# A decoder layer on eight cores: the input in two halves, and routing weights applied ahead of the up projection

## The chip, the cores and the metric

The kernel runs on the eight cores of one Trainium2 chip, two cores for each of four sequences. Each core handles every second output position of its sequence (375 or 374 kept of 384 computed). No core talks to another. The metric is the device time of the slowest core, in microseconds (us).

## The reference

An input of 4 x 750 x 64 goes through a convolution whose taps are turned by learned phases, a linear attention with decay, and a decoder layer with softmax attention and a mixture of eight experts of which two are taken for each token:

```
w_eff = cos(phases) * w_real - sin(phases) * w_imag        # 64 x 64 x 16 taps
h = conv1d(x, w_eff)                                       # 4 x 735 x 64
h = h + linear_attention(layernorm(h), decay 0.99)
z = layernorm(h)
x3 = z + wo(attention(rmsnorm(z, ln1_w)))                  # 4 heads of 16, 2 key heads, causal
flat = rmsnorm(x3, ln2_w)
probs = softmax(flat @ router_w.T);  tp, ti = top_k(probs, 2);  tp = tp / (sum(tp) + 1e-9)
for e in range(8):
    out += weights[:, e:e+1] * ((silu(flat @ w1[e].T) * (flat @ w3[e].T)) @ w2[e].T)   # hidden size 170
result = h + (x3 + out)
```

All of it is float32.

## The kernel before

The program is written out by hand for each engine, as one stream with semaphores. A core keeps features on partitions and tokens along the free dimension. For the convolution and the linear attention both parities of a sequence are held, one on partitions 0 to 63 (OWN) and one on 64 to 127 (OTHER), 384 columns each; from the softmax attention's queries on only its own 368 columns (USED) count, in three tiles of 128, 128 and 112 tokens, taken in the order 2, 0, 1.

**Front.** SP loads the phases, all of x in one transfer (L302), the third group of taps (L303), norm_t, the bias and q_decay_t; ScalarE's queue loads the first two groups of taps (L360). TensorE runs 11 filler matmuls (L785) meanwhile. VectorE reduces the phases, ScalarE takes their sine (L363) and loads its next table (L364), and VectorE scales the taps in four groups of two pairs: two multiplications (L556) and a subtraction (L560) for each, into w_conv. The convolution (L797) is 8 pairs of taps on two halves of 192 columns; a pair on a half is two matmuls, one for each parity, and each float32 matmul shows as two passes. Its order is written by hand: pairs 0 and 1 of both halves, then the rest of half 0, then the rest of half 1 with the centring (L806) and variance (L811) of half 0 between. ScalarE copies each finished half to h (L369); with the first, SP issues the load of attn_t (L308).

**Middle.** Linear attention, second norm, projections, scores, softmax and the product with v. The change leaves it as it is, but for a GpSimd memset.

**Routing.** For each tile: TensorE projects y_n by wo (L1084), VectorE adds x2 to give x3 (L688), ScalarE squares (L459), TensorE averages (L1090), ScalarE takes logarithm (L444) and power (L449), VectorE multiplies to give flat (L694), ScalarE copies flat to partitions 64 to 127 (L494). Two matmuls add the means and base (L1111, L1113) to bank 1, where the result gathers. Then TensorE makes the logits from flat (L1118); VectorE finds the two best (L729, L735) and works out their weights (L731 to L752), with an exponential on ScalarE (L496), which then loads its silu table (L497). TensorE transposes the weights (L1178), and ScalarE copies them to weights_t (L508).

**Feed-forward.** The 8 x 170 hidden rows are stacked into 11 blocks of 128. Block m: TensorE computes gate (rows 0 to 63 of the array) and up (rows 64 to 127) together (L1137), ScalarE takes silu (L514), VectorE multiplies (L721) into hid. The routing weight of each hidden row is spread over 128 partitions by a matmul with of_expert (L1159), copied by ScalarE to route for eight blocks (L502), and multiplied into hid by VectorE (L764) or GpSimd (L355). Then TensorE projects down (L1169), even blocks to partitions 0 to 63 of bank 1 and odd ones to 64 to 127. Four blocks run ahead of the spreads. ScalarE copies the odd sum (L518), VectorE adds the even one (L775), and SP stores (L314).

Of the kernel before, what the change touches and what calls it, by code (L numbers as in the profile page):

```python
# [15 lines left out]
B, S_IN, C, TAPS = 4, 750, 64, 16  # L16
# [6 lines left out]
XW = W + PAIRS  # L23
CHUNK = 64
# [11 lines left out]
NM = (NE * HID + 127) // 128  # L36
MP = NM * 128
ALPHA = float(np.float32(0.99))
# [3 lines left out]
IDLE = {"start": 11, "sq2": 0, "xn2": 0, "rot": 0, "stacks": 4, "yn": 0, "x3": 1, "flat": 1}  # L42
# [6 lines left out]
OUT_COLS = [("average_own", C), ("wo", C), ("den_sel", 128), ("router", NE), ("expert", NE), ("of_expert", MP)]  # L49
# [15 lines left out]
def audio_tower(nc, x, conv_c, norm_c, bias_row, q_decay, attn_c, out_c, w13, w2, out):  # L65
# [3 lines left out]
    with ExitStack() as ctx:  # L69
# [7 lines left out]
        x_in = sb("x_in", [128, 2, XW])  # L77
# [41 lines left out]
        mean_rows = sb("mean_rows", [128, W])  # L119
# [18 lines left out]
        x3 = sb("x3", [64, USED])  # L138
        sq3 = sb("sq3", [64, USED])
        rs3 = sb("rs3", [64, USED])  # L140
        flat = sb("flat", [128, W])
        base = sb("base", [64, USED])
# [6 lines left out]
        route = sb("route", [128, 8, USED])  # L149
        weight_parts = sb("weight_parts", [128, TILES, 128], f32r)  # L150
        weights_t = sb("weights_t", [64, USED], f32r)
        of_expert = sb("of_expert", [64, MP], f32r)
        total, share = sb("total", [128, TILES]), sb("share", [128, TILES])
        silu = sb("silu", [128, 3, USED])
# [6 lines left out]
        def bank(n, m=None):  # L161
# [3 lines left out]
        x_loaded = sem("x_loaded")  # L165
# [36 lines left out]
        flat_copied, of_expert_made = sem("flat_copied"), sem("of_expert_made")  # L202
        logits_done, logits_ready, exps_ready, top_step, weights_ready, weights_t_done, weights_t_ready = (
            sem(n) for n in ("logits_done", "logits_ready", "exps_ready", "top_step", "weights_ready",
                             "weights_t_done", "weights_t_ready"))
        up_done, silu_ready, hid_ready, spread_w_done, weighted, weighted_pool, route_ready, odd_done, even_done, odd_ready, out_ready = (
            sem(n) for n in ("up_done", "silu_ready", "hid_ready", "spread_w_done", "weighted", "weighted_pool", "route_ready", "odd_done",
# [6 lines left out]
        POOL_MADE, CONSTS_MADE, TRIG_STEPS = 7, 7, 6  # L214
# [47 lines left out]
        DEN_BANK, WO_BANK, MS_BANK = (3, 4, 2), (6, 7, 5), (3, 2, 0)  # L262
# [9 lines left out]
        BY_POOL = (0, 2, 4, 5, 6, 7)  # L272

        LAG = 4
        RING = 5

        ITEM_BANK = [2 + n for n in range(RING + 1)] + [2 + n % RING for n in range(2 * NM - RING - 1)]

        COPIED = 8
        WEIGHT_BANK = (0, 7) * (COPIED // 2) + tuple(ITEM_BANK[2 * NM - LAG:2 * NM - 1])  # L280

        def gate_bank(m):
            return ITEM_BANK[2 * m]

        def up_bank(m):
            return ITEM_BANK[2 * m + 1]
# [12 lines left out]
        def _(sp):  # L299
            at = columns(CONV_COLS)  # L300
            sp.dma_start(part["phase"], conv_c[:, at["phase"]]).then_inc(phase_in, 16)
            sp.dma_start(x_in[:].rearrange("p s t -> p (s t)"), x).then_inc(x_loaded, 16)  # L302
            sp.dma_start(conv_t[:, taps_at(2)], conv_c[:, taps_at(2)]).then_inc(taps_in[2], 16)  # L303
            sp.dma_start(norm_t[:], norm_c).then_inc(norm_in, 16)
# [13 lines left out]
        def _(pool):  # L318
# [8 lines left out]
            nc.gpsimd.memset(mean_rows[:], 0.0).then_inc(pool_made, 1)  # L327
            nc.gpsimd.memset(flat[OWN, USED:], 0.0).then_inc(pool_made, 1)
# [20 lines left out]
            pool.wait_ge(x3_ready, TILES)  # L349
            nc.gpsimd.tensor_tensor(base[:], cent2[:, 0:USED], x3[:], ALU.add).then_inc(base_ready, 1)  # L350

            for m in BY_POOL:
                pool.wait_ge(route_ready, m + 1)
                pool.wait_ge(hid_ready, m + 1)
                nc.gpsimd.tensor_tensor(hid[:, m], hid[:, m], route[:, m], ALU.mult).then_inc(weighted_pool, 1)  # L355

        @block.scalar
        def _(act):
# [145 lines left out]
            for m in range(NM):  # L504
# [4 lines left out]
                if LAG <= m < LAG + COPIED:  # L509
                    take_weights(m - LAG)  # L510
# [827 lines left out]
```

## Time and profile before

| what | value |
|---|---|
| median of three runs | 75.64 us (75.48 to 75.71) |
| the profiled execution's own time | 75.61 us |
| its span (slowest core, core 6) | 73.8 us |
| spans of the eight cores | 71.3 to 73.8 us |
| busy on core 6: PE, DVE, ACT, POOL | 64.0, 40.0, 37.0, 14.1 us |

The span runs from a core's first to its last instruction; the time holds some start and end around it. PE is TensorE, PEld its weight loads, DVE VectorE, ACT ScalarE, POOL GpSimd, SPq and ACTq the queues that issue transfers. A float32 matmul is two records of PE, and two or four matmuls on separate parts of the array may run together; the trace shows a record's length with its way through the array, so times between the starts of records tell more than their lengths.

### The profile page before, as it was taken

How to read it: one execution, taken by the hardware profiler on the slowest of the kernel's cores; microseconds unless marked ns; L12 is line 12 of the kernel's file. 1: busy time of each engine (PE TensorE's matmuls, PEld its weight loads, DVE VectorE, ACT ScalarE, POOL GpSimd, SP SyncE). 2: the span in 40 equal slices, each digit the busy share in tenths (PEclk: the TensorE clock that was granted, in tenths of full speed). 3: DMA queues.
4: the chain of work that ended last, by engine and by line, in shares of the span. 5: the costliest groups of instructions: out<-in, count | busy, mean ns of one | idle time of the engine just before them, and what ended most of it. 6: DMA issues, size and time to landing. Idle time of an engine off the chain costs nothing.

```text
span 73.8 us, 1362 instructions; the slowest of 8 cores (71.3 to 73.8 us)
## 1 busy us (share of the span) xinstructions
PE 64.0 (87%) x511; PEld 40.7 (55%) x513; DVE 40.0 (54%) x113; ACT 37.0 (50%) x86; POOL 14.1 (19%) x31
## 2 busy tenths in 40 slices
PE   3971999999999999987989999996799699999900
PEld 1321777556787748843656776663355367464400
DVE  4650894016563004989999941053338956957420
ACT  1580001256350279289226848738747879773020
POOL 6400000000004970000122200000500016669000
PEclk9999559999999999999999999999999999999995
DMA  0968500780007990000000000000000000000002
GB/s 1 139 184 253 199 0 0 185 366 9 0 0 240 397 395 29 0 4 4 0 0 0 0 9 0 0 0 0 0 0 0 0 0 9 0 0 0 0 0 51
DMA packets 1608, 4.57 MB, mean 62 GB/s; under 512 B 321, under 2 KB 642, under 8 KB 1602
## 3 DMA queue, kind: packets, MB, share of 16 engines
q1 hardware_dynamic: 1314, 4.22, 18.4%
q10 hardware_dynamic: 288, 0.26, 1.4%
q8 instruction: 4, 0.07, 0.3%
q14 instruction: 2, 0.02, 0.1%
HBM read 4.39 MB, written 0.09 MB: 61 GB/s over the span
## 4 chain that ended last, share of the span: by engine, by line
PE 67%; DVE 14%; DMA 8%; ACT 5%; issue 2%; SPq 1%; DVEq 0%; ACTq 0%
PE psum L797 9%; DMA x_in<-in_x 8%; PE psum L1137 7%; PE psum L1169 5%; DVE neg_max L663 5%; PE psum L1005 5%; PE psum L1022 4%; PE psum L1159 3%; DVE k_t L652 3%; PE psum L831 2%; PE psum L840 2%; PE psum L940 2%; PE psum L852 2%; PE psum L1008 2%; PE psum L806 2%
## 5 line engine op out<-in xcount | busy, mean ns | idle before, releaser
L797 PE MATMUL psum<-x_in,w_conv 128*64 128x192 f32 x64 | 7.6, 398 | 2.0 <-DMA x_in<-in_x 2.0
L1137 PE MATMUL psum<-flat,w_t 64*128 64x368 f32 x44 | 8.8, 492 | 0.0
L474 ACT ACTIVATE probs<-psum 128x768 f32<-128x768 f32 x8 | 6.2, 809 | 3.7 <-PE psum L1005 2.0
L797 PEld LDWEIGHTS psum<-x_in,w_conv 128*64 128x64 f32 x64 | 5.4, 167 | 4.1 <-DMA x_in<-in_x 2.5
L355 POOL TENSOR_TENSOR hid<-hid,route 128x368 f32<-128x368 f32 x6 | 5.7, 964 | 9.4 <-ACT route L502 9.3
L721 DVE TENSOR_TENSOR hid<-psum,silu 128x368 f32<-128x368 f32 x11 | 5.8, 538 | 2.7 <-ACT silu L514 2.5
L663 DVE TENSOR_REDUCE neg_max<-psum 128x1 f32<-128x768 f32 (+2 forms) x8 | 7.1, 951 | 0.1
L785 PE MATMUL psum<-idle 128*128 128x512 bf16 x15 | 5.1, 488 | 1.4 <-DVE idle L522 1.2
L1005 PE MATMUL psum<-q_t,k_t 128*128 128x256 f32 (+1 forms) x20 | 5.1, 360 | 0.3 <-DVE neg_max L663 0.3
L324 POOL MEMSET q_t<- 64x1536 f32 x1 | 1.4, 1372 | 20.6 <-DVE p_lin L587 20.6
L514 ACT ACTIVATE silu<-psum 128x368 f32<-128x368 f32 x11 | 5.0, 477 | 0.5 <-PE psum L1137 0.5
L1159 PE MATMUL psum<-weights_t,of_expert 64*128 64x368 f32 x11 | 5.3, 507 | 0.0
L977 PE MATMUL psum<-k_t,q_t 128*128 128x512 f32 (+1 forms) x16 | 4.8, 402 | 0.5 <-DVE k_t L652 0.5
L1137 PEld LDWEIGHTS psum<-flat,w_t 64*128 64x128 f32 x44 | 4.6, 185 | 1.0 <-issue 0.2
L1169 PE MATMUL psum<-hid,w_t 128*64 128x368 f32 (+1 forms) x24 | 4.2, 459 | 0.0
L502 ACT ACTIVATE route<-psum 128x368 f32<-128x368 f32 x8 | 3.8, 473 | 0.7 <-PE psum L1159 0.7
L369 ACT ACTIVATE h<-psum 128x192 f32<-128x192 f32 x2 | 0.7, 330 | 6.8 <-PE psum L797 6.8
L785 PEld LDWEIGHTS psum<-idle 128*128 128x128 bf16 x17 | 1.8, 116 | 3.9 <-issue 2.2
L1005 PEld LDWEIGHTS psum<-q_t,k_t 128*128 128x128 f32 x20 | 3.4, 194 | 0.9 <-issue 0.6
L977 PEld LDWEIGHTS psum<-k_t,q_t 128*128 128x128 f32 x16 | 2.8, 195 | 1.3 <-issue 0.7
L556 DVE TENSOR_TENSOR conv_t<-conv_t 128x128 f32<-128x128 f32 x8 | 2.0, 287 | 2.7 <-DMA conv_t<-in_conv_c 2.3
L629 DVE SCALAR_TENSOR_TENSOR xn<-psum,attn_t,rsn 128x192 f32<-128x192 f32 x2 | 0.8, 418 | 4.7 <-ACT rsn L402 4.7
(163 smaller groups left out, 120.0 us busy)
## 6 DMA issues: line engine op xcount, KB each, us to landing
attn_t<-in_attn_c SPq DMA_DIRECT2D x1, 993.0 KB, 4.9
out_t<-in_out_c SPq DMA_DIRECT2D x1, 840.0 KB, 5.8
w_t<-in_w SPq DMA_DIRECT2D x1, 704.0 KB, 7.1
x_in<-in_x SPq DMA_DIRECT2D x1, 392.0 KB, 5.9
w_t<-in_w SPq DMA_DIRECT2D x1, 352.0 KB, 7.5
norm_t<-in_norm_c SPq DMA_DIRECT2D x1, 292.0 KB, 7.4
conv_t<-in_conv_c ACTq DMA_DIRECT2D x2, 128.0 KB, 4.4
conv_t<-in_conv_c SPq DMA_DIRECT2D x1, 256.0 KB, 6.6
```

The lines of the kernel that those rows point to most:

```text
L355: nc.gpsimd.tensor_tensor(hid[:, m], hid[:, m], route[:, m], ALU.mult).then_inc(weighted_pool, 1)
L474: nc.scalar.activation(probs[:, some, g], bank(first, first + 2).rearrange("p a t -> p (a t)")[:, 0:768], ACT.Exp).then_inc(probs_ready, 1)
L514: nc.scalar.activation(silu[:, m % 3], bank(gate_bank(m))[:, 0:USED], ACT.Silu).then_inc(silu_ready, 1)
L663: nc.vector.tensor_reduce(neg_max[:, i, heads[0]:heads[-1] + 1], src.rearrange("p (h t) -> p h t", t=w), AX.X, ALU.max, negate=True).then_ ...
L721: nc.vector.tensor_tensor(hid[:, m], bank(up_bank(m))[:, 0:USED], silu[:, m % 3], ALU.mult)\
L785: nc.tensor.matmul(bank(n), idle[:, 0:128], idle[:], start=True, stop=True)
L797: last = nc.tensor.matmul(bank(n)[SIDES[s], 0:HALF], w_conv[:, j, :], x_in[:, s, HALF * n + j:HALF * n + j + HALF], start=(j == 0), stop=( ...
L977: nc.tensor.matmul(place, q_t[:, hh, 128 * i:128 * i + 128], keys, start=True, stop=not diag)
L1005: last = nc.tensor.matmul(place, k_t[:, g, m, s, :], q_t[:, 2 * g:2 * g + 2, t0:t0 + w], start=True, stop=not diag)
L1137: last = nc.tensor.matmul(bank(place)[:, 0:USED], w13_t[SIDES[k], 128 * m:128 * m + 128], flat[SIDES[k], 0:USED], start=True, stop=True)
L1159: nc.tensor.matmul(bank(WEIGHT_BANK[m])[:, 0:USED], of_expert[:, 128 * m:128 * m + 128], weights_t[:], start=True, stop=True).then_inc(spr ...
L1169: done = nc.tensor.matmul(bank(1)[side, some], w2_t[:, m, :], hid[:, m, some], start=(m == 1), stop=last)
```

## The change

It changes three places. In the front x comes as two transfers, with the third tap group between, the convolution finishes half 0 before it begins half 1, and each pair of taps is scaled by ScalarE (real part) and by one VectorE operation (imaginary part, with the sign turned in the phase). In the routing the projections of tiles 1 and 2 are added to x2 in PSUM, logits come from x3 with ln2_w folded into the router, and the token's norm factor (rs_tok, from a matmul of squares by token) multiplies them afterwards. In the feed-forward stage the weights are spread over the 64 features of each expert, two experts to a matmul, and multiply flat to give `routed`, the input of the up projection. Each expert has three parts of 64 hidden rows, the last padded; that makes 12 blocks in 6 jobs of two. Gates take an even expert's rows from partitions 0 to 63 and an odd one's from 64 to 127, ups the other way round. Jobs 2 and 5 hold parts of two experts in each block, as four 64x64 matmuls. Gates of jobs 0 to 2 are made in two pieces, the 112 tokens of tile 2 first.

```diff
+            sp.dma_start(x_in[0][:].rearrange("p s t -> p (s t)"), x_first).then_inc(x_loaded[0], 16)
             sp.dma_start(conv_t[:, taps_at(2)], conv_c[:, taps_at(2)]).then_inc(taps_in[2], 16)
+            sp.dma_start(x_in[1][:].rearrange("p s t -> p (s t)"), x_second).then_inc(x_loaded[1], 16)
...
+            def scale_real(n):
+                act.wait_ge(taps_in[min(n, 2)], 16)
+                for j in range(2):
+                    pair = 2 * n + j
+                    nc.scalar.activation(taps[:, n, 0, j], taps[:, n, 0, j], ACT.Copy, scale=trig[:, 0, pair:pair + 1])\
+                      .then_inc(real_scaled, 1)
+            scale_real(0)
             nc.scalar.preload_act_table_set("natural_log_exp_and_others")
+            for n in range(1, PAIRS // 2):
+                scale_real(n)
...
-                for k in range(2):
-                    nc.vector.tensor_tensor(taps[:, n, k], taps[:, n, k],
-                                            trig[:, k, pairs].unsqueeze(2).broadcast_to([128, 2, C]), ALU.mult)\
-                nc.vector.tensor_tensor(w_conv[:, pairs], taps[:, n, 0], taps[:, n, 1], ALU.subtract)\
+                    v.wait_ge(real_scaled, pair + 1)
+                    nc.vector.scalar_tensor_tensor(out=w_conv[:, pair], in0=taps[:, n, 1, j], scalar=trig[:, 1, pair:pair + 1],
+                                                   in1=taps[:, n, 0, j], op0=ALU.mult, op1=ALU.add).then_inc(conv_w, 1)
...
-            convolve(0, range(0, 2))
+            convolve(0, range(PAIRS))
             convolve(1, range(0, 2))
-            convolve(0, range(2, PAIRS))
-            convolve(1, range(2, 4))
             center(0)
-            convolve(1, range(4, 6))
+            convolve(1, range(2, 5))
             variance(0)
-            convolve(1, range(6, PAIRS))
+            convolve(1, range(5, PAIRS))
...
             log_ms(2)
+            copy_flat(0)
             inverse_root(1)
             inverse_root(2)
+            act.wait_ge(tok_done, TILES)
+            nc.scalar.activation(rs_tok[:], bank(TOK_BANK)[:, 0:TILES], ACT.Ln, bias=eps[:, 2:3]).then_inc(ln_tok_done, 1)
+            nc.scalar.activation(rs_tok[:], rs_tok[:], ACT.Exp, scale=-0.5).then_inc(rs_tok_ready, 1)
+            copy_flat(1)
+            copy_flat(2)
...
+            def route(p):
+                v.wait_ge(spread_w_done, p + 1)
+                v.wait_ge(flat_copied, TILES)
+                nc.vector.tensor_tensor(routed[:, p], bank(SPREAD_BANK[p])[:, 0:USED], flat[:], ALU.mult).then_inc(routed_ready, 1)
+            for p in range(3):
+                route(p)
+            for m in range(3):
                 hidden(m)
+            route(3)
+            for m in range(3, NM):
+                hidden(m)
...
+            def gate(j, tokens, free=True):
+                for k in range(2):
+                    m = 2 * j + k
+                    for expert, at in pieces(m):
+                        side = gate_side(expert)
+                        last = nc.tensor.matmul(bank(GATE_BANKS[j][k])[at, tokens],
+                                                w13_t[side, 128 * m + at.start:128 * m + at.stop], flat[side, tokens],
+                                                start=True, stop=True)
+            for j in range(EARLY):
+                gate(j, cols(2))
+            pe.wait_ge(flat_copied, TILES)
+            for j in range(EARLY):
+                gate(j, slice(0, 256), free=False)
...
+            gate(3, slice(0, USED))
+            spread_weights(0)
+            gate(4, slice(0, USED))
+            spread_weights(1)
+            spread_weights(2)
+            up(0)
+            up(1)
+            gate(5, slice(0, USED))
+            spread_weights(3)
+            up(2)
...
+            for j in range(JOBS):
+                down(j)
```

On TensorE, from its start to the first norm. Before (x_in and w_conv are the convolution's operands, idle the filler's):

```order
L785 MATMUL psum<-idle 128x512 x11
L797 MATMUL psum<-x_in,w_conv 64x192 x24
L806 MATMUL psum<-h,norm_t 128x192
L797 MATMUL psum<-x_in,w_conv 64x192 x4
L811 MATMUL psum<-sq,norm_t 128x192
L797 MATMUL psum<-x_in,w_conv 64x192 x4
L816 MATMUL psum<-bias_parts,first_row 128x388
```

And now:

```order
L846 MATMUL psum<-idle 128x512 x11
L857 MATMUL psum<-x_in,w_conv 64x192 x20
L866 MATMUL psum<-h,norm_t 128x192
L857 MATMUL psum<-x_in,w_conv 64x192 x6
L871 MATMUL psum<-sq,norm_t 128x192
L857 MATMUL psum<-x_in,w_conv 64x192 x6
L876 MATMUL psum<-bias_parts,first_row 128x388
```

20 matmuls instead of 24 stand ahead of the centring of half 0, 12 instead of 8 behind it.

On TensorE, from the matmuls into bank 1 to the first routed products. Before (flat against w_t is gate and up together, weights_t against of_expert a spread of weights):

```order
L1111 MATMUL psum<-mean_rows,first_row 64x368
L1113 MATMUL psum<-base,attn_t 64x368
L1118 MATMUL psum<-out_t,flat 128x8 x3
L785 MATMUL psum<-idle 128x512
L1137 MATMUL psum<-flat,w_t 128x368 x6
L1178 MATMUL psum<-eye_r,weight_parts 128x128 x2
L1178 MATMUL psum<-eye_r,weight_parts 128x112
L1137 MATMUL psum<-flat,w_t 128x368 x2
L1159 MATMUL psum<-weights_t,of_expert 128x368
L1137 MATMUL psum<-flat,w_t 128x368 x2
```

And now (flat against w_t is the gate alone, routed against w_t the up projection):

```order
L1193 MATMUL psum<-base,out_t 64x368
L1194 MATMUL psum<-y_n,out_t 64x368
L1218 MATMUL psum<-flat,w_t 128x112 x4
L1218 MATMUL psum<-flat,w_t 64x112 x4
L1218 MATMUL psum<-flat,w_t 128x256 x4
L1218 MATMUL psum<-flat,w_t 64x256 x4
L1262 MATMUL psum<-eye_r,weight_parts 128x128 x2
L1262 MATMUL psum<-eye_r,weight_parts 128x112
L1218 MATMUL psum<-flat,w_t 128x368 x2
L1226 MATMUL psum<-weights_t,of_pair 128x368
L1218 MATMUL psum<-flat,w_t 128x368 x2
L1226 MATMUL psum<-weights_t,of_pair 128x368 x2
```

The logits moved ahead of the two matmuls into bank 1, a filler is gone, and only gates stand ahead of the spreads.

On TensorE, the end of the program. Before:

```order
L1169 MATMUL psum<-hid,w_t 64x368 x2
L1159 MATMUL psum<-weights_t,of_expert 128x368
L1137 MATMUL psum<-flat,w_t 128x368 x2
L1159 MATMUL psum<-weights_t,of_expert 128x368
L1137 MATMUL psum<-flat,w_t 128x368 x2
L1159 MATMUL psum<-weights_t,of_expert 128x368
L1169 MATMUL psum<-hid,w_t 64x368 x2
L1159 MATMUL psum<-weights_t,of_expert 128x368 x3
L1169 MATMUL psum<-hid,w_t 64x368 x6
L1169 MATMUL psum<-hid,w_t 64x184 x2
```

And now:

```order
L1238 MATMUL psum<-routed,w_t 128x368 x4
L1218 MATMUL psum<-flat,w_t 64x368 x4
L1226 MATMUL psum<-weights_t,of_pair 128x368
L1238 MATMUL psum<-routed,w_t 64x368 x4
L1238 MATMUL psum<-routed,w_t 128x368 x4
L1238 MATMUL psum<-routed,w_t 64x368 x4
L1247 MATMUL psum<-hid,w_t 64x368 x12
```

All down projections moved behind the last up projection.

## Rows read from the trace of the kernel before

**Rows 1.** The cores: span and mean granted clock.

```profile
core 5: 73.5 us, clock 1.000
core 6: 73.8 us, clock 0.966
```

**Rows 2.** Timeline of core 6, front: start, length, what [idle before <- releaser].

```profile
4.25 1.28 ACT L364 ACT_TABLE_LOAD   x1
...
7.09 5.81 PE L797 MATMUL psum<-x_in,w_conv 128*64 128x192 f32 x48 [1.99 <-DMA x_in<-in_x]
...
12.30 0.33 ACT L369 ACTIVATE h<-psum 128x192 f32<-128x192 f32 x1 [6.77 <-PE psum L797]
...
15.60 0.33 ACT L369 ACTIVATE h<-psum 128x192 f32<-128x192 f32 x1
```

**Rows 3.** Timelines of core 5, front, and of core 4's convolution (last row).

```profile
9.43 0.49 DVE L556 TENSOR_TENSOR conv_t<-conv_t 128x128 f32<-128x128 f32 x2 [1.23 <-DMA conv_t<-in_conv_c]
...
10.31 2.26 PE L797 MATMUL psum<-x_in,w_conv 128*64 128x192 f32 x24 [0.91 <-DVE w_conv L560]
...
15.27 0.33 ACT L369 ACTIVATE h<-psum 128x192 f32<-128x192 f32 x1
...
6.44 4.13 PE L797 MATMUL psum<-x_in,w_conv 128*64 128x192 f32 x48 [0.37 <-DMA x_in<-in_x]
```

**Rows 4.** Windows of core 6: busy time, instructions, then clock, DMA share, GB/s.

```profile
7.40:10.80 3.40, 3.40 (x26) 2.56 (x24) 3.01 (x15) 0.00 (x0) 0.00 (x0) 0.50 0.29 108
```

**Rows 5.** Timeline of core 6, routing.

```profile
51.53 0.50 DVE L688 TENSOR_TENSOR x<-psum,x 64x128 f32<-64x128 f32 x2 [0.32 <-PE psum L1084]
...
52.67 0.61 ACT L444 ACTIVATE rs<-psum,eps 64x128 f32<-64x128 f32 x2 [0.30 <-PE psum L1090]
...
53.71 0.76 ACT L494 ACTIVATE flat<-flat 64x112 f32<-64x112 f32 x3
...
55.81 0.22 ACT L496 ACTIVATE exps<-lg 128x24 f32<-128x24 f32 x1 [1.35 <-DVE lg L731]
...
57.35 1.22 ACT L514 ACTIVATE silu<-psum 128x368 f32<-128x368 f32 x3
...
58.00 0.18 DVE L752 TENSOR_TENSOR weight_parts<-weight,weight_parts 128x24 fp32r<-128x24 f32 x1
...
58.81 0.47 ACT L508 ACTIVATE weights_t<-psum 64x368 fp32r<-64x368 f32 x1 [0.25 <-PE psum L1178]
...
59.43 0.40 PE L1159 MATMUL psum<-weights_t,of_expert 64*128 64x368 f32 x1
```

**Rows 6.** Chain that ended last, core 6, in order of time.

```profile
54.37 0.78 PE psum L1118 x6
...
61.40 0.62 PE psum L1137 x4
62.02 0.17 PE psum L1159
...
63.59 0.87 PE psum L1169 x4
...
67.87 2.37 PE psum L1169 x16
```

**Rows 7.** DMA of core 6: GB/s in slices of 1.85 us, and issues (KB, us to landing).

```profile
GB/s 1 139 184 253 199 0 0 185 366 9 0 0 240 397 395 29 0 4 4 0 0 0 0 9 0 0 0 0 0 0 0 0 0 9 0 0 0 0 0 51
...
x_in<-in_x SPq DMA_DIRECT2D x1, 392.0 KB, 5.9
...
conv_t<-in_conv_c SPq DMA_DIRECT2D x1, 8.0 KB, 2.0
```

**Rows 8.** Chain again: passes in one, two and four parts of the array.

```profile
18.80 0.75 PE psum L840 x5
...
19.99 0.81 PE psum L831 x12
...
47.47 1.54 PE psum L1022 x32
```

More of the change, by code:

```diff
@@ L348, in _ @@
             pool.wait_ge(cent2_ready, 1)
[L349 to L355, printed above, removed]
+            pool.wait_ge(x2_ready, 1)
+            nc.gpsimd.tensor_tensor(base[OWN], cent2[:], x2[:], ALU.add).then_inc(base_ready, 1)
         @block.scalar
@@ L426, in _ @@
             act.wait_ge(mean_done, 1)
-            nc.scalar.activation(mean_rows[0:1], bank(7)[0:1, 0:W], ACT.Copy).then_inc(mean_ready, 1)
+            nc.scalar.activation(base[C:C + 1], bank(7)[0:1, 0:W], ACT.Copy).then_inc(mean_ready, 1)
             act.wait_ge(spread_done, 1)
@@ L1110, in _ @@
+            pe.wait_ge(base_ready, 1)
             pe.wait_ge(mean_ready, 1)
[L1111 to L1119 removed]
@@ L1174, in _, with wait_free @@
-            for m in range(LAG - 1):
-                up(m)
+            nc.tensor.matmul(bank(1)[OWN, 0:USED], part["base_w"], base[:, 0:USED], start=True, stop=False)
+            nc.tensor.matmul(bank(1)[OWN, 0:USED], part["wo"], y_n[:, 0:USED], start=False, stop=False)
+            def wait_free(kind, n, k=0):
+                place = banks_of(kind, n)[k]
+                held = [(a, b, banks_of(a, b).index(place)) for a, b in FFN_ORDER[:FFN_ORDER.index((kind, n))]
+                        if place in banks_of(a, b)]
+                if held:
+                    a, b, which = held[-1]
+                    if a == "gate":
+                        pe.wait_ge(silu_ready, 2 * b + which + 1)
+                    elif a == "up":
+                        pe.wait_ge(hid_ready, 2 * b + which + 1)
+                    else:
+                        pe.wait_ge(routed_ready, b + 1)
@@ new lines, in gate @@
+            def gate(j, tokens, free=True):
+                if free:
+                    for k in range(2):
+                        wait_free("gate", j, k)
+                for k in range(2):
+                    m = 2 * j + k
[4 more added lines that the diff above has]
+                                                start=True, stop=True)
+                if tokens.start == 0:
+                    last.then_inc(gate_done, 1)
@@ new lines, in down @@
+            def down(j):
+                for n, side in enumerate(SIDES):
+                    m = 2 * j + n
+                    pe.wait_ge(hid_ready, m + 1)
+                    done = nc.tensor.matmul(bank(1)[side, 0:USED], w2_t[:, m, :], hid[:, m], start=(m == 1), stop=j == JOBS - 1)
+                    if j == JOBS - 1:
+                        done.then_inc((even_done, odd_done)[n], 1)
+            pe.wait_ge(w13_in, 16)
+            pe.wait_ge(flat_copied, 1)
+            pe.wait_ge(ln3_done, TILES)
```

371 lines of the change are left out of this document (190 added, 181 removed).

## The prediction

> **What bounds the kernel now.** I began with the cores [rows 1]: the result is the slowest of eight, and they end up to 2.5 us apart, although all do the same work. The chain of waits, read next, is mostly TensorE's and begins with the load of x; idle time on the other engines is mostly cover. So I went through the timeline of the front, core by core. On core 6 the convolution starts when x has landed, at 7.09, and the two copies of its result into h start at 12.30 and 15.60 [rows 2]. On core 5 the convolution pauses for the third group of taps: that is scaled from 9.43, TensorE resumes at 10.31, and the second copy starts at 15.27 [rows 3]. From the second copy on the cores run alike (73.8 - 15.60 = 58.2 us on core 6, 73.5 - 15.27 = 58.2 on core 5), so a core's end is told by its second copy of h. Core 6 is last because TensorE was granted 0.50 of its clock, 1.2 GHz, from 7.4 to 10.8, after a wait for x [rows 4]; 48 passes of the convolution (four make a pair of taps on a half) took 5.81 us there and 4.13 on core 4 [rows 2, 3].
>
> Then the end of the program. The routing chain runs on VectorE until 58.2, its result is transposed and copied by ScalarE at 58.81, and the first spread of routing weights follows at 59.43 [rows 5]. From there TensorE is all but continuously the chain, to 70.23 [rows 6], and a copy and an addition close it.
>
> **The front.** (a) x is loaded as two halves of 200 KB (128 x 400 numbers each); the third group of taps stands between them. So 192 KB less lie ahead of those taps. In the slices up to there the core moved 139 to 253 GB/s [rows 7]: 0.8 to 1.4 us earlier, I take 1.1. The second half arrives about when the taps did before, 8.3 on core 6 and 9.4 on core 5, and is wanted later than that. SP issues one more load, 0.4 us, while its queue is full anyway; norm_t and the two behind it move by 18 KB.
> (b) Scaling a group was two multiplications and a subtraction, 0.88 us from landing to TensorE's use (9.43 to 10.31) [rows 3]. Now a pair needs one ScalarE scaling (128x64; bounds 0.22, a 128x24 exponential, and 0.33, the 128x192 copy [rows 2, 5]; I take 0.24, nearer the first) and one VectorE operation (bounds 0.18, on 128x24, and 0.25, half of the 0.49 for two on 128x128 [rows 3, 5]; I take 0.20), with hops 0.55 us. Saved: 0.3. Later pairs follow every 0.24, faster than TensorE uses them (4.13 us for 12 half-pairs, 0.34 each). The second table load, 1.28 us at 4.25 [rows 2], now stands ahead of the scalings of groups 2 to 4, and ends, with group 1's scalings ahead of it, near 6.0. Those pairs are wanted after the first two, 5.2 + 0.7 at the earliest, so it costs nothing; it would be in front if x landed before 5.
> (c) Half 0 is finished first, so the first two pairs of half 1, which filled the wait for taps, now stand behind: 2 x 0.34 = 0.7 back.
> Net for core 5: -1.1 - 0.3 + 0.7 = -0.7, its second copy at 14.6. Core 6, with taps at 7.2, comes to about 13.4, and to 15.1 if it is granted the low clock again (5.81 - 4.13 = 1.7). I take 14.6 for the slowest against 15.60: **-1.0 us**; bounds -1.3 (taps 1.4 us earlier, no low clock) and -0.2 (0.3 earlier, core 5). The load of attn_t is issued when half 0 is done, so it moves along, and so do the loads after it. Two edits I cost at nothing. The sign change of the imaginary phases, one small operation, is covered until the first half of x lands; without that cover it costs 0.1. VectorE's eight bias operations, which follow the scaling, come earlier by what the taps do, and TensorE asks for them after half 1.
>
> **The routing chain.** (d) The squares of tiles 1 and 2 are taken from PSUM instead of from x3, which drops an addition (0.50 for the two at 51.53, some 0.3 until the first square [rows 5]). But ahead of those projections TensorE now gets four identity passes, four per-token passes and one filler, some 0.8 us, of which its wait for y_n hides about 0.5. Net 0.
> (e) Logits now come from x3 and not from the normalised rows: after the mean squares (read by ScalarE from 52.67) two per-token groups make them ready near 53.4, about where two times four passes at 0.13, in pairs, end, while the six passes of L1118 ended at 55.15 [rows 5, 6]. What is late next is ScalarE: logarithms to 53.28, then a copy of flat 0.25, two powers 0.50 and the two new 128x3 operations (0.22 each, as the 128x24 exponential) reach 54.5; VectorE's subtraction and new multiplication, 0.2 each, 54.9; two more copies of flat 55.1 (0.76 for three) [rows 5]. The exponential starts at 55.15, not 55.81: -0.65.
> (f) VectorE's chain after it loses one link of 0.2 and starts 1.0 earlier: done at 57.1 instead of 58.2. The transposes need TensorE. It runs the two matmuls that add x and the means (1.5 us, as L1111 and L1113 [rows 6]) to 54.9, then three gate jobs, each cut by tokens into 112 (0.25: two passes at L1118's 0.13, set by loading weights) and 256 (0.62 x 256/368 = 0.43), with four changes of array shape at 0.13 (see h): 2.5 us, to 57.4.
> (g) ScalarE: table load 1.28, three silus 1.22, so free at 57.9; transposes plus 0.58 give 58.0. The copy of the weights starts at 58.0 against 58.81 [rows 5], the first spread at 58.6: **-0.8 us**; bounds -1.1 (f alone) and -0.2 (ScalarE not earlier, only its order).
>
> **The feed-forward stage after the first spread.** (h) Removed: 7 of 11 spreads, eight route copies of ScalarE, eleven weighings (five on VectorE, six on GpSimd). Added: four multiplications of flat by weights, and a twelfth block. GpSimd keeps only base, off the path since it no longer waits for x3. VectorE has 16 multiplications at 0.48 to 0.54 as before, 7.7 to 8.6 us; ScalarE nine silus. Both are shorter than TensorE: 2 gate jobs, 6 up jobs, 6 down jobs. A pair of 368-column matmuls in two tiles takes 0.62, a spread 0.17 [rows 6]: 14 x 0.62 + 4 x 0.17 = 9.4. Changes of array shape: the four passes of L1169 inside the stage took 0.87 instead of 0.62 [rows 6], 0.13 a change; six make 0.8. Waits (up 0 for the routed rows) 0.3. Sum 10.5, against 70.2 - 59.6 = 10.6 from the same point before [rows 6]. **-0.1 us**; bounds -0.9 (no price for changes) and +0.8. Here gate 5 stands behind silu 9 and holds spread 3, on which VectorE's fourth product and eight of its hidden products wait; by 61.4 silu 9 is done, so I price it at nothing; should it be late, up 2 to 5 are too.
> The price of 0.62 holds for the third job of each kind only if its four 64x64 matmuls run together. Rows show two 64x64 tiles together, writing one bank (L831, 12 passes of 129 columns in 0.81, 0.07 a pass, where L840's 128 columns in one tile take 0.15), and four column tiles together (L1022, 32 passes of 128 to 256 columns in 1.54) [rows 8]. Four quadrants no row shows; 0.62 is the lower bound, 1.24 the upper, and both neighbours speak for the lower.
> The Trainium skill (TensorEngine Tiling (Array Packing), Restrictions and Gotchas) says that different row tiles cannot access one PSUM bank at the same time. By that rule these jobs would take 1.24, and the time would be rival B's. L831's row, two row tiles into one bank at half the time per pass, does not agree.
>
> **Sum.** 73.8 - 1.0 - 0.8 - 0.1 = 71.9 of span. The profiled execution took 75.61 for 73.8; the median of three is 75.64, the same. So 75.6 - 1.9 = **73.7 us**.
>
> **The rivals.**
> A. The halves of x land hardly sooner: a load's time is mostly not its bytes. For it: even conv_t's first 8 KB need 2.0 us [rows 7]. Against: x took 5.9 at 392 KB [rows 7]. With 0.3 us instead of 1.1, the front gives 0.2: 74.5 us.
> The Trainium skill (DMA: Bandwidth & Descriptors, Anatomy of one DMA) gives 2.0 us plus bytes over 436 GB/s for one DMA, fitted on GpSimd's path. That is 2.9 us for x and 2.5 for a half; the time would then be this rival's. The 5.9 us of x do not agree.
> B, slower than before. The four quadrants run two by two. Place: the third and sixth gate and up jobs. Price: 0.62 each for gate 5, up 2 and up 5, and 0.65 for the two pieces of gate 2, which hold the transposes: 2.5, less 0.2 of waits. 73.7 + 2.3 = 76.0. It turns slower when more than three of the four jobs pay. For: no row with four quadrants. Against: both rows above.
> C. The low clock goes, the taps come 1.4 us earlier, and the shape changes hide: 73.7 - 0.4 - 0.8 = 72.5. For: core 5's clock was 1.000 [rows 1]. Against: the 0.87 of L1169.
> D. The change doesn't shorten the routing chain: rs_tok waits behind the copies and ScalarE is no earlier; 0.6 lost, 74.3.
>
> **Chances.** Forecast 0.50 (own range 73.0 to 74.4), A 0.13, B 0.13, C 0.14, D 0.10. About 0.3% (0.2 us) is what a measurement of this kernel can tell from no change. Slower: nearly all of B less its milder half, 0.09; same: 0.06, the rest of B with A's edge; faster 0.85. Range 72.2 to 75.2: it takes in C, A, D, and leaves out B and what lies below C.
>
> **What would show it.** Copy of h on the slowest core: half 1 at 14.6 and 3.9 to 4.0 us after half 0 (3.3 before). Start of the exponential 0.65 earlier relative to the projections, of the weights copy 0.8. Third-type jobs: 8 passes in 0.62 or 1.24. From first spread to the last down 10.5. Wrong would be: exponential not earlier (D), the copy of h under 0.4 earlier (A), more than 11.5 us after the spread (B), or TensorE at 0.50 anywhere after 16 us.

## The result and the profile after

The changed kernel takes **73.59 us** (median of four) against 75.67 for the kernel before on the same chip: a ratio of 0.9724, interval 0.9688 to 0.9759. Forecast were 73.7 us. Of each kernel some executions are slowed on one or both dies of the chip; the medians below are over all executions, and the ratios, intervals, averaged spans and counts of cores over the others alone.

The cores of the profiled execution, which took 73.39 us:

```profile
core 4: 70.9 us, clock 0.992
core 5: 71.6 us, clock 1.000
core 6: 71.0 us, clock 1.000
```

They end 0.7 us apart, where before it was 2.5, and core 6, the slowest of before, is no longer behind. Its granted clock was 0.966 [rows 1]; no core is under 0.991 now, and the page's clock row shows no slice below nine tenths:

```profile
PEclk9999999999999999999999999999999999999999
```

The timeline of core 5, now the slowest, in the front (start, length, what, and in brackets the idle time before it and what ended that):

```profile
3.60 0.17 DVE L585 TENSOR_SCALAR conv_t<-conv_t 128x8 f32<-128x8 f32 x1 [1.28 <-DMA conv_t<-in_conv_c]
3.73 2.34 PE L846 MATMUL psum<-idle 128*128 128x512 bf16 x5
...
5.17 0.59 ACT L393 ACTIVATE conv_t<-conv_t 128x64 f32<-128x64 f32 x2
5.66 0.48 DVE L603 SCALAR_TENSOR_TENSOR w_conv<-conv_t 128x64 f32<-128x64 f32 x2 [0.78 <-ACT conv_t L393]
5.77 1.28 ACT L398 ACT_TABLE_LOAD   x1
6.06 0.88 PEld L857 LDWEIGHTS psum<-x_in,w_conv 128*64 128x64 f32 x8 [0.90 <-DMA x_in<-in_x_first]
6.09 1.20 PE L857 MATMUL psum<-x_in,w_conv 128*64 128x192 f32 x8
7.07 1.54 ACT L393 ACTIVATE conv_t<-conv_t 128x64 f32<-128x64 f32 x6
...
7.85 2.83 PE L857 MATMUL psum<-x_in,w_conv 128*64 128x192 f32 x32 [0.56 <-DVE w_conv L603]
...
10.08 0.33 ACT L405 ACTIVATE h<-psum 128x192 f32<-128x192 f32 x1 [1.47 <-PE psum L857]
...
14.04 0.33 ACT L405 ACTIVATE h<-psum 128x192 f32<-128x192 f32 x1 [0.26 <-PE psum L857]
```

These answer to [rows 2, 3]. The second copy of h on the slowest core starts at 14.04 instead of 15.60. The convolution stops once more for scaled taps and goes on at 7.85, where core 5 went on at 10.31 before. But it now stops a group earlier, and what it waits for is not a transfer: ScalarE loads its table from 5.77 and scales the second group only from 7.07. All six scalings then run without a wait, so the third group of taps had landed too.

Ahead of the table load stand the sine, the reduction of the phases and, first of all, their own load of 8 KB, whose first use (L585) is at 3.60. On five of the eight cores the second copy of h starts 10.44 or 10.45 after that use, on the other three 10.51 to 10.66. On those five it is no longer x that sets the end of the front, and core 5 is the slowest core because its phases landed last (on the other cores L585 starts at 2.89 to 3.49).

The routing chain and the first spread on the same core, which answer to [rows 5]:

```profile
53.15 2.71 PE L1218 MATMUL psum<-flat,w_t 64*128 64x112 f32 x32
...
53.53 0.22 ACT L548 ACTIVATE exps<-lg 128x24 f32<-128x24 f32 x1
55.07 1.22 ACT L553 ACTIVATE hid<-psum 128x368 f32<-128x368 f32 x3
...
55.37 0.18 DVE L811 TENSOR_TENSOR weight_parts<-weight,weight_parts 128x24 fp32r<-128x24 f32 x1
55.80 0.54 PE L1262 MATMUL psum<-eye_r,weight_parts 128*128 128x128 f32 x3
...
56.37 0.47 ACT L558 ACTIVATE weights_t<-psum 64x368 fp32r<-64x368 f32 x1
...
56.94 0.40 PE L1226 MATMUL psum<-weights_t,of_pair 64*128 64x368 f32 x1
```

Counted from the second copy of h (a count in which all cores agree within 0.05 us), in us:

| | before | after |
|---|---|---|
| exponential of the logits | +40.21 | +39.50 |
| weights split and ready | +42.58 | +41.51 |
| copy of the weights | +43.21 | +42.34 |
| copy of the odd half, at the end | +54.66 | +53.98 |
| end of the span | +58.2 | +57.57 |

So 1.56 us of the 2.2 in the slowest span lie ahead of the second copy of h, 0.87 between it and the weights, and 0.2 are given back behind them. The chain that ended last shows where (start, length, what):

```profile
53.22 2.64 PE psum L1218 x32
55.87 0.47 PE psum L1262 x3
...
57.16 0.19 PE psum L1226
57.34 0.80 PE psum L1218 x4
58.15 0.32 PE psum L1226 x2
58.47 1.48 PE psum L1238 x8
59.95 0.78 PE psum L1218 x8
60.73 0.36 PE psum L1226
61.08 3.00 PE psum L1238 x24
64.08 3.91 PE psum L1247 x24
68.01 0.48 ACT odd_sum L562
```

The eight matmuls of gate 5, four 64x64 quadrants in each of two rounds, take 0.78 in the chain. That is 0.62 and a change of shape, and not 1.24. The timeline tells what the chain's longer pieces hold:

```profile
57.26 0.30 PEld L1218 LDWEIGHTS psum<-flat,w_t 64*128 64x128 f32 x4 [0.16 <-ACT hid L553]
...
58.35 0.99 DVE L818 TENSOR_TENSOR routed<-psum,flat 128x368 f32<-128x368 f32 x2 [0.42 <-PE psum L1226]
...
59.00 0.35 PEld L1238 LDWEIGHTS psum<-routed,w_t 64*128 64x128 f32 x4 [0.27 <-DVE routed L818]
```

Gate 4 waits for a silu that has its bank; the up projections wait for routed rows, whose multiplications VectorE starts 0.42 late for want of the second spread, which stands behind gate 4.

### The profile page after: what moved, and what is told of

It is laid out like the page before. It is cut to its first block, busy times and chain, and to the rows that moved or that the text cites. A ratio compares the mean times of both kernels' runs of the same rounds, so it can differ in the third digit from the quotient of the medians.

```text
span 71.6 us, 1456 instructions; the slowest of 8 cores (70.9 to 71.6 us)
## 1 busy us (share of the span) xinstructions
PE 65.1 (91%) x552; PEld 39.4 (55%) x552; DVE 39.0 (54%) x112; ACT 35.9 (50%) x89; POOL 8.5 (12%) x25
## 4 chain that ended last, share of the span: by engine, by line
PE 74%; DVE 10%; ACT 6%; DMA 4%; issue 1%; DVEq 0%
PE psum L857 7%; PE psum L1218 7%; PE psum L1238 6%; PE psum L1247 5%; DVE neg_max L706 5%; PE psum L1063 5%; PE psum L1080 4%; DMA conv_t<-in_conv_c 4%; DVE k_t L695 3%; PE psum L891 2%; PE psum L900 2%; PE psum L998 2%; PE psum L912 2%; ACT L398 2%; PE psum L1066 2%; PE psum L866 2%
## 5 line engine op out<-in xcount | busy, mean ns | idle before, releaser
L846 PE MATMUL psum<-idle 128*128 128x512 bf16 x17 | 6.7, 543 | 1.2 <-DVE idle L566 1.2
L824 DVE TENSOR_TENSOR hid<-psum,hid 128x368 f32<-128x368 f32 x12 | 5.5, 529 | 0.1
L553 ACT ACTIVATE hid<-psum 128x368 f32<-128x368 f32 x12 | 4.7, 476 | 1.4 <-PE psum L1218 1.4
L1218 PE MATMUL psum<-flat,w_t 64*128 64x112 f32 (+5 forms) x48 | 5.3, 399 | 0.0
L1238 PE MATMUL psum<-routed,w_t 64*128 64x368 f32 (+1 forms) x32 | 4.6, 494 | 0.0
L1247 PE MATMUL psum<-hid,w_t 128*64 128x368 f32 x24 | 3.9, 476 | 0.0
L1218 PEld LDWEIGHTS psum<-flat,w_t 64*128 64x128 f32 (+1 forms) x48 | 2.4, 158 | 1.9 <-issue 0.9
L818 DVE TENSOR_TENSOR routed<-psum,flat 128x368 f32<-128x368 f32 x4 | 2.1, 539 | 2.5 <-PE psum L1226 2.5
L1037 PE MATMUL psum<-neg_q,eye_b 128*128 128x256 bf16 x12 | 3.3, 283 | 0.0
L1080 PE MATMUL psum<-probs,v_aug 128*32 128x112 f32 (+2 forms) x80 | 3.1, 289 | 0.2 <-ACT probs L516 0.2
```

Of the source, the lines that this page charges most:

```text
L553: nc.scalar.activation(hid[:, m], bank(GATE_BANKS[m // 2][m % 2])[:, 0:USED], ACT.Silu).then_inc(silu_ready, 1)
L824: nc.vector.tensor_tensor(hid[:, m], bank(UP_BANKS[m // 2][m % 2])[:, 0:USED], hid[:, m], ALU.mult)\
L846: nc.tensor.matmul(bank(n), idle[:, 0:128], idle[:], start=True, stop=True)
L1080: last = nc.tensor.matmul(bank(2 - some // 2)[HG * hh:HG * hh + HG, t0:t0 + used], v_aug[:, s, m, g, :], probs[:, some, g, at + w * of_two ...
L1218: last = nc.tensor.matmul(bank(GATE_BANKS[j][k])[at, tokens], w13_t[side, 128 * m + at.start:128 * m + at.stop], flat[side, tokens], start ...
L1238: last = nc.tensor.matmul(bank(UP_BANKS[j][k])[at, 0:USED], w13_t[side, 128 * m + at.start:128 * m + at.stop], routed[side, expert // 2], ...
```

## The experiments

Besides the time, each run is read by two numbers that one core's bad luck does not carry: the slowest and the median core's span, each averaged over the kernel's executions. Less the end's distance from the second copy of h (58.2 with the old rest, 57.6 with the new), they give that copy. Where there is no ratio, these two stand in for it.

**Front alone** (x in halves, new order, new scaling, everything behind h as before).

```
...
-            convolve(0, range(0, 2))
+            convolve(0, range(PAIRS))
             convolve(1, range(0, 2))
-            convolve(0, range(2, PAIRS))
-            convolve(1, range(2, 4))
...
```

> The kernel before with the new front alone (x in two halves, taps scaled on two engines, half 0 first); routing and feed-forward stage as before. Theory: the front is worth what the slowest core's second copy of h gained, 15.60 to 14.04, about 1.4 us: 74.2 us, ratio 0.981. Rival (half of that gain is only that core 6 was not granted the low clock in the one profiled execution): 0.7 us, ratio 0.991, as in the prediction's step for core 5.

Measured 74.38 us, ratio 0.9832 (0.9772 to 0.9891). The second copy of h is at 14.02 on the slowest core, the last copy 54.64 and the end 58.28 behind it, as before the change. The theory held; the rival's 0.991 lies outside the interval.

**Rest alone** (the front as before: one x, old order, old scaling).

> The changed kernel with the old front put back (x in one transfer, taps scaled on VectorE, old order of pairs). Theory: routing and feed-forward stage are worth 0.6 to 0.7 us: 75.0 us, ratio 0.991. Rival (the stage after the first spread gives its gain back whole): ratio 1.00. The two parts should add up to the whole change's 0.972 if they don't meet anywhere.

74.89 us, 0.9869 (0.9791 to 0.9947): second copy at 15.25, the last copy 53.97 and the end 57.55 behind it, as after the change. The interval holds the theory's 0.991 and leaves out the rival's 1.00. The product of the two ratios is 0.970, against 0.972 for the whole: within their intervals the two parts add.

**x in one transfer**, the rest of the change kept.

```
-            sp.dma_start(x_in[0][:]..., x_first).then_inc(x_loaded[0], 16)
+            sp.dma_start(x_in[:]..., x).then_inc(x_loaded, 16)
...
-            sp.dma_start(x_in[1][:]..., x_second).then_inc(x_loaded[1], 16)
```

> The changed kernel with x in one transfer again, everything else new. Theory (the halves land sooner because fewer bytes lie ahead): x lands near 7.1 instead of 5.5 and the third tap group some 1 us later, the second copy of h comes 0.8 to 1.2 us later: 74.5 us, ratio 0.984. Rival A of the prediction (a load's time is mostly not its bytes): under 0.3 us lost, ratio 0.975.

75.64 us, 1.0005 (0.9959 to 1.0051): nothing of the gain is left, a larger loss than either theory gave. The slowest core, 7 (timeline, then windows: busy time and count of PE, PEld, DVE, ACT, POOL, then TensorE's clock, DMA share, GB/s):

```profile
7.51 5.47 PE L856 MATMUL psum<-x_in,w_conv 128*64 128x192 f32 x40 [1.81 <-DMA x_in<-in_x]
...
16.33 0.33 ACT L404 ACTIVATE h<-psum 128x192 f32<-128x192 f32 x1 [0.26 <-PE psum L856]
```

```profile
5.80:7.50 1.70, 0.00 (x0) 0.00 (x0) 0.43 (x2) 1.32 (x2) 0.00 (x0) 1.00 0.92 283
...
8.50:11.50 3.00, 3.00 (x20) 2.26 (x22) 2.36 (x12) 1.06 (x4) 0.00 (x0) 0.52 0.13 32
```

TensorE idles for 1.81 us until x lands, and is then granted 0.52 of its clock, 1.2 GHz, as core 6 was before [rows 4]. Also the other cores lose: half 0 first asks for all taps at once, and with one x these land behind its 392 KB; on core 0:

```profile
9.16 1.06 ACT L392 ACTIVATE conv_t<-conv_t 128x64 f32<-128x64 f32 x4 [1.63 <-DMA conv_t<-in_conv_c]
```

**x in halves with the old order and the old scaling**, everything else as before the change.

> The kernel before with x in two halves alone: taps scaled on VectorE and the pairs in the old order (two pairs of half 0, two of half 1, then the rest of half 0). Theory (the bytes ahead of the third group of taps are the gain, the order is not): the second half of x lands near 8.5, about when it is wanted, so the second copy of h on the slowest core is at 14.0 to 14.5 and the ratio is that of the front alone, 0.983 to 0.988. Rival (halves pay only with half 0 first): the convolution stops for the second half of x after two pairs, the second copy is at 15.0 or later, ratio 0.993 or more.

There is no ratio; two executions count, at 75.48 and 74.60 us. The theory's 14.0 to 14.5 for the slowest core fell, and the stop that the rival named is there. Core 5:

```profile
5.92 0.87 PE L799 MATMUL psum<-x_in,w_conv 128*64 128x192 f32 x8
...
8.21 3.48 PE L799 MATMUL psum<-x_in,w_conv 128*64 128x192 f32 x40 [1.42 <-DMA x_in<-in_x_second]
...
14.39 0.33 ACT L371 ACTIVATE h<-psum 128x192 f32<-128x192 f32 x1
```

The convolution starts early, does its two pairs on half 0, and stops 1.42 us for the second half of x. On core 4, the slowest, it stops 2.92 us, until 9.27, and the second copy is at 15.45.

**Taps scaled on VectorE alone**, halves and new order kept.

> The changed kernel with the taps scaled on VectorE alone as before, x in halves and half 0 first kept; the table load is then off the path of the taps. Theory (the new scaling is 0.3 us shorter a group but puts the table load of 1.28 us into the path): about even, ratio 0.969 to 0.975. Rival (the scaling on two engines is what brings the front's gain): 0.3 us or more lost, ratio 0.977.

73.37 us, 0.9723 (0.9666 to 0.9781), the same as with the two engines. The interval does not rule out the rival's 0.977, but the copies of h show no loss of 0.3. With the runs above this makes a square; the second copy of h in us, slowest core / median core, from the averaged spans:

| | x in one | x in halves |
|---|---|---|
| old order | 15.4 / 14.2 (31 executions; the kernel before), 15.2 / 14.3 (4; the rest alone) | 15.0 / 14.4 (2) |
| half 0 first | 16.1 / 14.7 (11; new scaling) | 14.1 / 13.6 (6; old scaling), 14.2 / 13.6 (3; new scaling) |

The halves alone bring 0.2 to 0.4 us on the slowest core, over two executions only, and nothing on the median one. The order alone costs 0.7 to 0.9 and 0.4 to 0.5, and together they gain 1.0 to 1.3 and 0.6 to 0.7. The order alone was run with the new scaling only; with the halves, the scaling on two engines brings nothing in either direction that these runs can tell.

**The second table load behind all scalings.**

```
             scale_real(0)
-            nc.scalar.preload_act_table_set("natural_log_exp_and_others")
             for n in range(1, PAIRS // 2):
                 scale_real(n)
+            nc.scalar.preload_act_table_set("natural_log_exp_and_others")
```

> The changed kernel with ScalarE's second table load moved behind all scalings of taps. The prediction held that load for covered; in the trace after, the chain goes through it (5.77 to 7.05 on core 5), and group 2 is scaled only then. Theory: the load costs 0.5 to 0.9 us: 73.0 us, ratio 0.965. Rival (the taps of groups 2 to 4 would not be there anyway): no change, 0.972.

73.55 us, 0.9767 (0.9706 to 0.9829), slowest and median copy 14.4 / 13.6: no gain. The trace of core 5 shows what is late next:

```profile
6.79 1.06 ACT L393 ACTIVATE conv_t<-conv_t 128x64 f32<-128x64 f32 x4 [1.01 <-DMA conv_t<-in_conv_c]
...
7.59 2.18 PE L856 MATMUL psum<-x_in,w_conv 128*64 128x192 f32 x24 [0.43 <-DVE w_conv L602]
```

With the second group scaled early, the third waits for its transfer. The theory that taking the load off the path is a gain fell.

**Quadrants two by two**: the order of the two 64-row pieces is the same in both blocks of a job, so that both want the same quadrant.

```
-    rest = [((2 * p, 2), (2 * p + 1, 0))[::1 if p % 2 == 0 else -1] for p in range(EXPERT_PAIRS)]
+    rest = [((2 * p, 2), (2 * p + 1, 0)) for p in range(EXPERT_PAIRS)]
```

> The changed kernel with the parts of jobs 2 and 5 laid so that both blocks of a job use the same two quadrants of the array: their four 64x64 matmuls can't all run together. This is the prediction's rival B made real. Theory: each of the four such jobs takes 1.24 us instead of 0.62, and the whole loses 1.8 to 2.4: 75.7 us, ratio 1.000. Rival (TensorE isn't what bounds the stage, VectorE's products are): under 0.8 lost, ratio below 0.983.

76.04 us, 1.0069 (1.0021 to 1.0117): the whole gain is gone, and the loss of 2.45 is at the upper end of the theory's 1.8 to 2.4. The copy of the weights comes 0.60 later (+42.94) and the copy at the end 2.43 later (+56.41). Gate 5 here, and in the changed kernel:

```profile
60.11 1.45 PE L1218 MATMUL psum<-flat,w_t 64*64 64x368 f32 x8
```

```profile
59.88 0.85 PE L1218 MATMUL psum<-flat,w_t 64*64 64x368 f32 x8
```

The same eight matmuls take 0.60 longer when only two can run at a time. The whole worth of this part of the change hangs on the `[::-1]` of one line.

**The quadrant jobs last of each kind.**

```
-    for p in range(0, EXPERT_PAIRS, 2):
-        jobs += [whole[p], whole[p + 1], (rest[p], rest[p + 1])]
+    jobs = whole + [(rest[p], rest[p + 1]) for p in range(0, EXPERT_PAIRS, 2)]
```

> The changed kernel with the jobs numbered so that the two of 64x64 matmuls are jobs 4 and 5: no change of array shape among the early gates (four fewer), as many as before behind the first spread. Theory (a change costs 0.13 us, and the transposes wait for the gates, 0.25 us in the trace after): 0.2 us gained at the transposes, at most 0.1 at the end since ScalarE's silus stand ahead of the copy of the weights: ratio 0.970 to 0.972. Rival (a change costs nothing): 0.972 and the transposes where they were.

73.39 us, 0.9729 (0.9655 to 0.9802). The copy of the weights is at +42.16 and that at the end at +53.88, 0.18 and 0.10 earlier: the direction is shown by the trace, and is less than the times can tell. The transposes now start as soon as the weights are ready:

```profile
55.17 0.54 PE L1260 MATMUL psum<-eye_r,weight_parts 128*128 128x128 f32 x3 [0.23 <-DVE weight_parts L809]
```

**The second spread ahead of gate 4.**

> The changed kernel with the second spread put ahead of gate 4 instead of behind it, in bank 0, and gate 4 in bank 2. In the trace after VectorE idles 0.4 us for the second spread, and TensorE waits 0.2 and 0.5 us for routed products ahead of up 0 and up 1. Theory: those waits are the 0.35 us by which the stage came out longer than predicted: 0.3 to 0.5 gained, 73.2 us, ratio 0.967. Rival (the time only moves to gate 4's or gate 5's bank, held by a silu): nothing, 0.972.

73.61 us, 0.9747 (0.9685 to 0.981), the copy at the end 0.13 later. In the trace:

```profile
56.91 0.57 PE L1226 MATMUL psum<-weights_t,of_pair 64*128 64x368 f32 x2
57.35 0.99 DVE L818 TENSOR_TENSOR routed<-psum,flat 128x368 f32<-128x368 f32 x2 [1.82 <-PE psum L1226]
57.59 0.30 PEld L1218 LDWEIGHTS psum<-flat,w_t 64*128 64x128 f32 x4 [0.41 <-ACT hid L553]
```

VectorE's pause is gone, but gate 4, which had to give one bank up for the spread, now waits 0.41 for a later silu. The wait moved.

**The early gate jobs in one piece, then also the weights copied after two silus.**

```
-            for j in range(EARLY):
-                gate(j, cols(2))
...
-                gate(j, slice(0, 256), free=False)
+                gate(j, slice(0, USED))
```

> The first three gate jobs are no longer cut by tokens into 112 and 256 and run in one piece once all of flat is copied, so that the transposes of the weights start when the weights are ready, at +41.5 after the second copy of h and not at +41.76. Theory (ScalarE's three silus end only 0.1 before the transposes do, so two chains meet there): the copy of the weights stays at +42.25 to +42.34, ratio 0.971 to 0.974. Rival (TensorE's early gates hold the copy, as the prediction had it): copy at +42.1, ratio 0.969.

73.44 us, 0.9739 (0.9653 to 0.9825), copy of the weights at +42.42: neither theory. Core 5, with its second copy of h at 13.88:

```profile
53.50 2.29 PE L1218 MATMUL psum<-flat,w_t 64*128 64x368 f32 x16 [0.43 <-ACT flat L534]
...
55.72 0.55 PE L1260 MATMUL psum<-eye_r,weight_parts 128*128 128x128 f32 x3
```

The three jobs take 2.22 us to the transposes instead of 2.65, but begin at +39.62 and not at +39.11, for they need all of flat; the transposes follow at +41.84 and not at +41.76.

> As the kernel without the cut, and ScalarE copies the weights after two silus and not after three. Theory: both chains ahead of the copy are then shorter, copy of the weights at +42.05 to +42.1, but gate 4 still waits for the fourth silu, so the last copy comes only 0 to 0.1 earlier than after the change (+53.9 to +53.98), ratio 0.971 to 0.973. Rival: the whole 0.25 arrives at the end, last copy at +53.73, ratio 0.969.

74.14 us, 0.98 (0.9681 to 0.9918); the copy of the weights stays at +42.42, the last copy falls back to +54.42. Two rows of core 5:

```profile
55.87 0.47 ACT L558 ACTIVATE weights_t<-psum 64x368 fp32r<-64x368 f32 x1 [0.54 <-PE psum L1260]
...
56.84 0.40 PE L1226 MATMUL psum<-weights_t,of_pair 64*128 64x368 f32 x1 [0.19 <-ACT hid L553]
```

ScalarE is now 0.54 early and waits for the transposes, so without the cut it is TensorE that holds the copy, as it was with three silus ahead of it, where ScalarE waited 0.17. And the first spread writes a bank that the third silu reads: with that silu behind the copy, it starts 0.97 after the copy of the weights and not 0.57.

**All of these together** (late table load, jobs in one piece, copy after two silus, quadrant jobs last).

> Everything that moved a start the right way together: the second table load behind all scalings of taps, early gates in one piece, weights copied after two silus, the blocks of four quadrants as the last two jobs of each kind. Theory (their parts add): last copy at +53.75 to +53.85 after the second copy of h, that at 14.0 on the slowest core, ratio 0.969 to 0.972. Rival (each hides behind the same waits): last copy at +53.88 or later, ratio 0.973.

73.80 us, 0.9762 (0.9643 to 0.9882), last copy at +54.38: the first spread's wait for the third silu stands here as well. Core 5, with its second copy of h at 13.48:

```profile
55.16 0.54 PE L1257 MATMUL psum<-eye_r,weight_parts 128*128 128x128 f32 x3
```

Here the early gates hold the transposes as in the kernel without the cut, and from the same start, +39.62. The transposes start at +41.68 and not at +41.84: one change of array shape fewer stands among the gates. No version beat the change by more than the measurement can tell; quadrants last is the only one whose trace is shorter.

## Why the prediction came out, point by point

**The front, -1.0 forecast.** On the profiled slowest core it was -1.56; from the averaged spans, with new scaling and old rest, 73.6 to 72.5 or -1.1. The first lies outside the bounds of this term (-1.3 to -0.2), the second inside. The place was right (taps and x earlier, second copy 3.96 behind the first, 3.9 to 4.0 foreseen), and rival A, that the halves land hardly sooner, is out: with one x the whole gain is gone. But three of its terms were off.
- (a), the taps 1.1 us earlier, was too small. On core 5 they were scaled from 9.43 [rows 3]; now ScalarE scales them in the run that began at 7.07, behind two scalings of the second group and so by 7.7, and in the kernel with the late table load they had landed by 6.79. The first half of x takes 4.5 us from issue to landing where x took 5.9 [rows 7]; the transfer's row on core 5:

```profile
x_in<-in_x_first SPq DMA_DIRECT2D x1, 200.0 KB, 4.5
```

The Trainium skill (DMA: Bandwidth & Descriptors, Anatomy of one DMA) gives 2.0 us plus bytes over 436 GB/s, by estimate 2.9 and 2.5 us for these two sizes. The traces agree neither with the times nor with the 0.4 between them; it is 1.4 here, between core 6 before and core 5 after.
- (b), the second table load costs nothing, failed. The convolution did stop 0.56 us behind it. That it costs nothing in the end is true for another reason, shown by the kernel with the late load: the third group's transfer is right behind. The 0.3 that scaling on two engines was to save are not found (ratio 0.9723 without it, 0.9724 with it). From landing to TensorE's use it takes 0.80 with the late load (6.79 to 7.59), where 0.55 was forecast and 0.88 stood before [rows 3]. Two small operations of L393 took 0.59 where 0.24 each was taken, two of L603 0.48 where 0.20 each was.
- (c), 0.7 given back for half 0 first, was two pairs on half 1. With the stop a group earlier, 56 passes stand behind it and not 40 (16 at the 0.086 of a pass in 4.13 for 48 [rows 3] make 1.4); measured from the resumption to the second copy, 6.19 against 4.96, it is 1.2. Resumed 2.46 earlier, less 1.23, is core 5's -1.23, where -0.7 was forecast.

What the prediction took for one term each were two halves of one thing: the order needs the split and the split needs the order, as the square of runs shows.

**Core 6's low clock.** The prediction kept it as a possibility (15.1). It is frequent before: some core has a mean granted clock of 0.977 or less in 10 of 31 executions of the kernel before in 1 of 4 of the rest alone and in 7 of 11 with one x and half 0 first, but in none of the 52 of the kernels with halves and half 0 first. In the kernel before the slowest span is 74.0 us on average with it and 73.5 without, 73.6 over all, so by estimate its going is some 0.2 of the front's 1.1. In the profiled execution on core 5 the filler matmuls now last until x has landed (3.73 to 6.07, then the convolution at 6.09), where TensorE was idle for 1.99 on core 6 [rows 2]. With one x it came on core 7, after an idle 1.81, and not on core 0, after 1.58. But with the halves in the old order TensorE was idle for 2.92 on core 4 and kept the full clock, 2.4 GHz, behind it (windows of that core):

```profile
6.40:9.20 2.80, 0.00 (x0) 0.00 (x0) 1.56 (x7) 0.00 (x0) 0.00 (x0) 1.00 0.62 191
9.30:12.00 2.70, 2.70 (x34) 2.39 (x36) 1.82 (x8) 0.00 (x0) 0.00 (x0) 1.00 0.02 5
```

So an idle stretch alone does not bring it, and what does stays open.

**The routing chain, -0.8 forecast**, measured -0.87. The projections begin 0.26 later than before relative to h (some 0.3 foreseen: 0.8 less the hidden 0.5), the exponential 0.71 earlier (0.65), the weights are ready 1.07 earlier (1.0 to 1.1). (f) said that TensorE's early gates then hold the transposes: ready at 55.55, they start at 55.80. They hold the copy of the weights too: with the quadrant jobs last the transposes start at +41.58 instead of +41.76 and the copy at +42.16 instead of +42.34, with the silus where they were. So ScalarE, which (g) had free 0.1 before the copy, was free at least 0.18 before it, though the row of its silus seems to end just ahead of the copy (at 56.29; the copy starts at 56.37). Cutting by tokens, to which the prediction gave only a price, is worth starting half a microsecond sooner and is paid back but for 0.08. Of the two edits behind it, the squares from PSUM cost and saved nothing that shows (first square at the same distance from h). Rival D is out.

**The feed-forward stage, -0.1 forecast**, measured +0.24 from the first spread to the last copy (11.07, against 10.83). In the chain, in which the prediction counted its 10.5 against 10.6, it is 10.83 (57.16 to 67.99) against 10.63. Two terms of the sum failed, and both were too small. The six changes of shape, priced at 0.8, took 1.06: gate 5 0.16 above its 0.62, spread 3 0.19 above its 0.17, ups 2 to 5, with three changes, 0.52 above their 2.48, and the downs, with one ahead of them, 0.19 above their 3.72. That one change costs 0.16 is measured apart from this, by the transposes of the kernel without the cut and of all together (+41.84, +41.68). The waits, priced at 0.3, took 0.42: ups 0 and 1 1.48 for 1.24 (the routed rows), and gate 4 0.80 for 0.62 (a silu, which had no price at all). That gate 5 costs no more than its change of shape where it stands was right, and rival C, which let these changes hide, got only its earlier taps and its clock; spread 3 and VectorE's product came in time for what follows.

**Rival B**, quadrants two by two, was the forecast's one large risk. It was refuted by L1218's eight in 0.78, and its price was tested: made to happen, it gave 76.04 where 76.0 was worked out from the forecast's 73.7. The end came 2.43 later, for four jobs at 0.60 to 0.62 each. The Trainium skill (TensorEngine Tiling (Array Packing), Restrictions and Gotchas) says that different row tiles cannot access one PSUM bank at the same time. In gate 5 each bank receives, on different partitions of it, pieces of two experts that stand on different row tiles, and the eight matmuls take as long as four in two tiles: the trace does not agree.

**The sum.** The profiled execution, 73.39, came out 0.3 better than forecast: the front by 0.56 and the routing chain by 0.13 (to the first spread, -0.93 for -0.8), less 0.34 of the last stage. The number is nearer than the steps: errors of opposite sign bring the median, 73.59, to within 0.1 of the 73.7, and that is luck.

## What to carry to other kernels

Here splitting a load paid only with an order of work that can use the first part for long, and that order only with the split: test and price such a pair as one. When a wait is taken off a chain, look for the bank or transfer that is due a tenth of a microsecond later; here four attempts at a visible wait (the table load, the second spread, the cut, the copy of the weights) each met another right behind it. Where narrow matmuls are packed into the array, the tile that each piece occupies is worth as much as the packing: one reversed pair in a list was 2.4 us.

## What the runs showed of the hardware

Four 64x64 quadrants of TensorE run together, and two of them on different rows into one bank: eight matmuls of 368 columns in 0.85 us, the same as four in two 64x128 tiles (0.89), and 1.45 when only two quadrants are free of each other. A change of array shape in the chain cost 0.16 to 0.19 here. TensorE's clock was 1.2 GHz behind 1.99 and 1.81 us of idle time on two cores, and 2.4 GHz behind 1.58 and 2.92 on two others.
